# Attention heads on one core: four of twelve weight evictions a unit on ScalarE, the causal mask as a select, the denominators on GpSimd

## What was changed

Of the twelve evictions of a unit's transposed weights, jobs 3, 6, 8 and 10 are done by ScalarE, with a semaphore of their own, at four places in its order; the other eight stay on VectorE. `JOBS`, and with it which job takes whose bank, is not changed. The causal mask on GpSimd, a product with a triangle of ones loaded from memory, is now a select by position without that tile and its load. The addition of 1e-6 to the row totals moves from VectorE (twice a unit, four columns) to GpSimd (once, eight columns), and the reciprocals on VectorE are taken once a unit.

```diff
+        TR_ACT = [3, 6, 8, 10]
+        TR_DVE = [j for j in range(TJ[QT]) if j not in TR_ACT]
+
+        def wait_weights_t(eng, w, jobs):
+            wait(eng, wt_done, w.count(len(TR_DVE), sum(j < jobs for j in TR_DVE)))
+            wait(eng, wta_done, w.count(len(TR_ACT), sum(j < jobs for j in TR_ACT)))
...
@@ take_bank
+                    elif kind0 == "tr" and k0 in TR_ACT:
+                        pe.wait_ge(wta_done, b.count(len(TR_ACT), TR_ACT.index(k0) + 1))
                     elif kind0 == "tr":
-                        pe.wait_ge(wt_done, b.count(12, k0 + 1))
+                        pe.wait_ge(wt_done, b.count(len(TR_DVE), TR_DVE.index(k0) + 1))
...
@@ ScalarE
+                def weights_t(d, job):
...
+                    act.wait_ge(tr_done, w.count(12, job + 1))
+                    if (w + -1).exists():
+                        act.wait_ge(pv_done, (w + -1).count(2, half + 1))
+                    src = place(w, "tr", job)[:, 0:(b - a) * P].rearrange("p (k n) -> p k n", n=P)
+                    act.activation(wt[half][:, a:b, col:col + P], src, ACT.Copy).then_inc(wta_done, 1)
...
-                total(-1, 6); weights_o_hi(-2); sign(0, 1); total(-1, 7); z_upper(-1, 0); exp(0, 0)
-                sign(0, 2); qk_upper(1, 0); sign(0, 3); exp(0, 1); total(0, 0); sign(0, 4)
+                total(-1, 6); weights_o_hi(-2); sign(0, 1); total(-1, 7); z_upper(-1, 0); weights_t(-1, 8); exp(0, 0)
+                sign(0, 2); qk_upper(1, 0); sign(0, 3); weights_t(-1, 10); exp(0, 1); total(0, 0); sign(0, 4)
                 exp(0, 2); qk_upper(1, 1); exp(0, 3); total(0, 1); sign(0, 5); total(0, 2); exp(0, 4)
-                z_upper(-1, 1); sign(0, 6); exp(0, 5); total(0, 3); weights_qk_hi(1); values_t(1, 0)
+                z_upper(-1, 1); sign(0, 6); weights_t(0, 3); exp(0, 5); total(0, 3); weights_qk_hi(1); values_t(1, 0)
                 sign(0, 7); exp(0, 6); values(1, 0); qk_upper(1, 2); values_t(1, 1); total(0, 4)
-                sign(1, 0); weights_v_hi(1); values(1, 1); exp(0, 7); total(0, 5); qk_upper(1, 3)
+                sign(1, 0); weights_v_hi(1); values(1, 1); exp(0, 7); total(0, 5); weights_t(0, 6); qk_upper(1, 3)
...
@@ GpSimd
-                    pool.tensor_tensor(a, a, tri[:, :], ALU.mult).then_inc(mask_done, 1)
+                    pool.affine_select(a, a, [[-1, P]], ALU.is_ge, 0.0, 0, 1).then_inc(mask_done, 1)
...
+                def denominators(d):
...
+                    pool.wait_ge(sum_done, w.count(8, 8))
+                    pool.tensor_scalar(den_eps[:, w.batch, :], den[:, w.batch, :], 1e-6, None,
+                                       ALU.add).then_inc(dene_done, 1)
...
-                mask(0, 1); weights_o_lo(-2); rotation_sum(1, 0); mask(0, 2); weights_v_lo(0)
+                mask(0, 1); weights_o_lo(-2); rotation_sum(1, 0); denominators(-1); mask(0, 2); weights_v_lo(0)
...
@@ VectorE
-                def reciprocals(d, c):
+                def reciprocals(d):
...
-                weights_t(-1, 7); magnitudes(0, 0); rotate(1, K0); negate(0, 0); weights_t(-1, 8)
+                weights_t(-1, 7); magnitudes(0, 0); rotate(1, K0); negate(0, 0); 
                 z_lower(-1, 0); weights_t(-1, 9); magnitudes(0, 1); rotate(1, Q0); negate(0, 1)
-                reciprocals(-1, 1); magnitudes(0, 2); weights_t(-1, 10); weights_t(-1, 11)
+                reciprocals(-1); magnitudes(0, 2); weights_t(-1, 11)
                 negate(0, 2); rotate(1, K1); magnitudes(0, 3); magnitudes(0, 4); negate(0, 3)
                 rotate(1, Q1); weights_t(0, 0); negate(0, 4)
                 magnitudes(0, 5); weights_t(0, 1); negate(0, 5); z_lower(-1, 1); weights_t(0, 2)
-                weights_t(0, 3); magnitudes(0, 6); add_out(-1, 0); negate(0, 6); reciprocals(0, 0)
+                magnitudes(0, 6); add_out(-1, 0); negate(0, 6);
                 add_out(-1, 1); weights_t(0, 4); magnitudes(0, 7); weights_t(0, 5); add_out(-1, 2)
-                weights_t(0, 6); negate(0, 7); add_out(-1, 3)
+                negate(0, 7); add_out(-1, 3)
```

More of the change, by code:

```diff
@@ L428, with heads_block @@
 RAW = 3 * KT * DH + 3
-def heads_block(nc, w_qkv, w_o, acc, xt_hi, xt_lo, ident, raw, raw_o, tri, cos, sin,
-                raw_in, raw_o_in, tri_in, tables_in):
+def heads_block(nc, w_qkv, w_o, acc, xt_hi, xt_lo, ident, raw, raw_o, cos, sin,
+                raw_in, raw_o_in, tables_in):
     QT = S // P
@@ L508, in heads_block @@
         wt_done = sem("a_wt_done")
+        wta_done = sem("a_wta_done")
         dene_done = sem("a_dene_done")
@@ L694, in values @@
                                    ACT.Copy).then_inc(v_done, 1)
+                def weights_t(d, job):
+                    w = u + d
+                    if not w.exists():
+                        return
+                    t = tile_of(job)
+                    half, col = t // 4, t % 4 * P
+                    a = 4 * (job - TJ[t])
+                    b = min(a + 4, t + 1)
+                    act.wait_ge(tr_done, w.count(12, job + 1))
[3 more added lines that the diff above has]
+                    act.activation(wt[half][:, a:b, col:col + P], src, ACT.Copy).then_inc(wta_done, 1)
                 def z_upper(d, c):
@@ L798, in _ @@
             o_lo_of(0)
-            pool.wait_ge(tri_in, 16)
             slot(Unit(0, -1))
@@ L878, in reciprocals @@
                         return
[L879 to L884, removed]
+                    dve.wait_ge(dene_done, w.count(1, 1))
+                    dve.reciprocal(rec[:, w.batch, :], den_eps[:, w.batch, :]).then_inc(rec_done, 1)
                 def z_lower(d, c):
@@ L901, in add_out @@
                         dve.wait_ge(acc_done, (w + -1).count(4, q + 1))
-                    dve.wait_ge(rec_done, w.count(2, q // 2 + 1))
+                    dve.wait_ge(rec_done, w.count(1, 1))
                     for i in range(2):
@@ L985, in value_product @@
                     if part == 0:
-                        pe.wait_ge(wt_done, w.count(12, TJ[4 * c + 4]))
+                        wait_weights_t(pe, w, TJ[4 * c + 4])
                         take_bank(pe, w, "pv", c)
@@ L1742, in build @@
             raw_o = ahead_sb("a_raw_o", [P, D])
-            tri = ahead_sb("a_tri", [P, P])
             cos = ahead_sb("a_cos", [P, S])
@@ L1747, in build @@
             raw_o_in = ctx.enter_context(nc.semaphore("a_raw_o_in"))
-            tri_in = ctx.enter_context(nc.semaphore("a_tri_in"))
             tables_in = ctx.enter_context(nc.semaphore("a_tables_in"))
@@ L1753, in load_first_head @@
                 sp.dma_start(raw_o[:, :], w_o[0]).then_inc(raw_o_in, 16)
-                sp.dma_start(tri[:, :], tri_d).then_inc(tri_in, 16)
                 sp.dma_start(cos[:, :], cos_t).then_inc(tables_in, 16)
@@ L1758, in build @@
             front_block(nc, x, idx, lut, b_o, ident_d, acc, xt_hi, xt_lo, ident, load_first_head)
-            heads_block(nc, w_qkv, w_o, acc, xt_hi, xt_lo, ident, raw, raw_o, tri, cos, sin,
-                        raw_in, raw_o_in, tri_in, tables_in)
+            heads_block(nc, w_qkv, w_o, acc, xt_hi, xt_lo, ident, raw, raw_o, cos, sin,
+                        raw_in, raw_o_in, tables_in)
         back_block(nc, w_in, b_q, b_kv, w_out, b_out, gb, w_fc, w_proj, cos_r, sin_r, out,
```

## The program it belongs to

```python
def _L0_attn_ref(resid_pre, W_Q, W_K, W_V, W_O, b_Q, b_K, b_V, b_O):
    q = jnp.einsum('bpd,hde->bphe', resid_pre, W_Q) + b_Q
    k = jnp.einsum('bpd,hde->bphe', resid_pre, W_K) + b_K
    v = jnp.einsum('bpd,hde->bphe', resid_pre, W_V) + b_V
    q = _apply_rotary(q, cos, sin)
    k = _apply_rotary(k, cos, sin)
    scores = jnp.einsum('bqhd,bkhd->bhqk', q, k) / ATTN_SCALE
    scores = jnp.where(causal[None, None], scores, 0)      # 0, not -inf
    max_v = jnp.max(jnp.abs(scores), axis=-1, keepdims=True)
    sgn = jnp.sign(scores)
    attn_w = sgn * jnp.exp(sgn * scores - max_v)
    attn = attn_w / (jnp.sum(jnp.abs(attn_w), axis=-1, keepdims=True) + 1e-06)
    z = jnp.einsum('bkhd,bhqk->bqhd', v, attn)
    out = jnp.einsum('bqhd,hdm->bqm', z, W_O) + b_O
    return out
```

## The kernel as it stood

| | before |
|---|---|
| time, median of 3 | 1374.12 us |
| the profiled execution's own time | 1373.98 us |
| its span | 1371.7 us |
| TensorE matmul busy | 1227.6 us (89%) |
| VectorE busy | 1060.7 us (77%) |
| GpSimd busy | 983.3 us (72%) |
| ScalarE busy | 842.1 us (61%) |
| mean granted TensorE clock | 0.956 of full speed |

### Profiler output for the unedited kernel

One profiled execution on the slowest core, in us unless ns is written; L12 is line 12 of the kernel. 1 busy time (PEld: TensorE's weight loads), 2 busy tenths in 40 slices (PEclk: granted clock), 3 DMA queues, 4 the chain that ended last, 5 costly groups with the idle time before them and its releaser, 6 DMA issues. The chain is left out here.

```text
span 1371.7 us, 20965 instructions
## 1 busy us (share of the span) xinstructions
PE 1227.6 (89%) x6466; PEld 979.6 (71%) x6466; DVE 1060.7 (77%) x2384; ACT 842.1 (61%) x1692; POOL 983.3 (72%) x930
## 2 busy tenths in 40 slices
PE   1257987899999999999999999999999999856976
PEld 1136875687878777788777778787877778635876
DVE  5984215789888888888888888888888888658633
ACT  2663323777777676777777677777767677725421
POOL 2563325988888888888888888888888887616442
PEclk9977997999999999999999999999999999978788
DMA  5000000000000000000000000000000000020001
GB/s 179 0 1 1 0 1 12 17 1 17 1 17 1 17 16 1 17 1 16 1 16 15 3 17 1 16 1 16 1 16 16 2 5 1 1 96 1 1 16 46
DMA packets 11740, 20.74 MB, mean 15 GB/s; under 512 B 1392, under 2 KB 8048, under 8 KB 11632
## 3 DMA queue, kind: packets, MB, share of 16 engines
q1 hardware_dynamic: 11056, 17.14, 3.9%
q10 hardware_dynamic: 576, 2.26, 0.4%
HBM read 17.30 MB, written 2.10 MB: 14 GB/s over the span
## 5 line engine op out<-in xcount | busy, mean ns | idle before, releaser
L770 POOL TENSOR_TENSOR a_g<-a_g,a_e 128x128 f32<-128x128 f32 (+7 forms) x256 | 365.2, 1427 | 52.2 <-ACT a_e L649 50.3
L640 ACT ACTIVATE a_g<-a_scores 128x128 f32<-128x128 f32 (+7 forms) x256 | 166.0, 649 | 174.5 <-PE a_scores L79 123.6
L991 PE MATMUL a_bank<-a_wt,a_v 128*128 128x512 f32 (+3 forms) x768 | 266.4, 490 | 2.3 <-DVE a_wt L873 1.3
L649 ACT ACTIVATE a_e<-a_e,a_nmax 128x128 f32<-128x128 f32 (+7 forms) x256 | 197.2, 770 | 88.1 <-DVE a_nmax L834 88.1
L873 DVE COPY a_wt<-a_bank 128x512 f32<-128x512 f32 (+3 forms) x384 | 208.9, 551 | 21.8 <-PE a_bank L974 18.4
L991 PEld LDWEIGHTS a_bank<-a_wt,a_v 128*128 128x128 f32 x768 | 139.7, 191 | 101.2 <-issue 80.8
L824 DVE CUSTOM_DVE_ANT_0 a_e<-a_scores,a_g 128x128 f32<-128x128 f32 (+7 forms) x256 | 189.9, 751 | 11.1 <-POOL a_g L762 6.4
L853 DVE SCALAR_TENSOR_TENSOR a_rot_b<-a_bank,a_bias,a_sin 64x512 f32<-64x512 f32 x256 | 192.1, 750 | 3.7
L974 PE MATMUL a_bank<-ident,a_g 128*128 128x128 f32 x1152 | 184.9, 274 | 6.9 <-DVE a_z_lo L892 3.3
L777 POOL TENSOR_TENSOR a_rot_a<-a_rot_a,a_rot_b 128x512 f32<-128x512 f32 x128 | 164.8, 1287 | 24.5 <-DVE a_rot_b L853 24.5
L762 POOL TENSOR_TENSOR a_g<-a_g,a_tri 128x128 f32<-128x128 f32 x256 | 117.5, 459 | 84.9 <-ACT a_g L640 83.9
(11 more groups left out here) (194 smaller groups left out, 2493.7 us busy)
## 6 DMA issues: line engine op xcount, KB each, us to landing
a_raw<-in_w_qkv SPq DMA_DIRECT2D x16, 385.5 KB, 3.0
acc<-in_x SPq DMA_DIRECT2D x4, 512.0 KB, 12.1
a_raw_o<-in_w_o SPq DMA_DIRECT2D x16, 128.0 KB, 3.0
out<-acc SPq DMA_DIRECT2D x8, 256.0 KB, 2.2
f_idx<-in_idx ACTq DMA_DIRECT2D x2, 688.0 KB, 6.7
f_idx<-in_idx ACTq DMA_DIRECT2D x1, 768.0 KB, 9.8
b_w_in<-in_w_in SPq DMA_DIRECT2D x1, 768.0 KB, 4.4
b_w_raw<-in_w_fc SPq DMA_DIRECT2D x1, 640.0 KB, 7.1
```

Of the source, the lines that this page charges most:

```text
L640: act.activation(g[:, j % 4, 0:(j + 1) * P], scores[j % 2][:, 0:(j + 1) * P], ACT.Sign).then_inc(sign_done, 1)
L649: act.activation(r, r, ACT.Exp, bias=nmax[:, w.batch, t:t + 1], scale=1.0).then_inc(exp_done, 1)
L770: pool.tensor_tensor(a, a, e[:, t % 4, 0:(t + 1) * P], ALU.mult).then_inc(mult_done, 1)
L991: last = pe.matmul(bank[:, a:CH], v[:, w.batch, k, :], wt[c][:, k, a:CH], start=(k == 0), stop=(k == 4 * c + 3))
```

## Expected

The prediction took TensorE to bound the heads. From 1374 us it added 70 for thirty late first key projections and 3 for the other moved evictions, less 2 gained at idle edges: 1445 us, range 1424 to 1466.

## Measured

New time over old: 1.0815, so slower.

The changed kernel took 1484.76 us (median of 4 runs, 1483.84 to 1488.34); the kernel before took 1373.64 us beside it. The ratio is 1.0815 with a 95% interval of 1.0795 to 1.0835: slower by 111 us.

The account below looks back on a forecast made before the run.

Parts of the forecast that it names:

- The three other moved evictions: Evictions of jobs 3, 8 and 10 on ScalarE: margins of 0.6 us or more, little cost, 3 us in the sum.
- Gives almost nothing there; only the idle edges could gain: Relieving VectorE and GpSimd in the TensorE-bound heads: only their idle edges gain, 1 to 3 us in all.
- The strongest way to the other side: ScalarE does exp and total before values, or the projection's bank is free; edges alone move, 1372 us; chance of faster 0.03.

## Looking back

### Why the prediction was right on the cause and wrong on the size

The forecast was 1445 us (1424 to 1466), slower because one moved eviction holds a PSUM bank. The direction and the mechanism held; the time, 1484.8 us, is outside the range, and the step that failed is the sum: it had no term for TensorE's clock (30 us as measured), and 3 us for the other moved evictions where one of them cost 12.5 to 14.7.

**Main cause: the eviction of transpose job 6 frees its bank too late (held).** The first key projection of the next slot takes the PSUM bank of job 6, one of the twelve groups of transposed weights of a unit. VectorE emptied it just in time; on ScalarE the copy stands behind the second values copy, the exp of tile 7 and the total of tile 5, and that chain begins with transposes of TensorE itself. The prediction said that it cannot run ahead and put the slip at 2.35 us (its own figures, 715.6 - 713.23, give 2.37). Measured: the projection starts 2.44 us later a slot by the starts (0.14 us after the last transposes before, 2.58 after), 30 x 2.44 = 73 us, against 70 forecast. With job 6 alone put back on VectorE the kernel took 1380.8 us instead of 1484.8; with job 6 alone moved in the kernel before it took 1483.1, and the stall was the same 2.44 us although ScalarE had three evictions fewer to do. With job 6 still on ScalarE but ahead of the values copy, the same work in another order, it took 1384.1: the load of ScalarE is not the cause. The Trainium skill, in "PSUM — Partial Sum Buffer", section "Engine vs sequencer instructions", says that ScalarE's queue is strict first in, first out; the trace agrees, since the copy started at 704.40 us, right behind the total of tile 5, though its transposes had been done since about 701.2.

**The missing term: the clock.** "The projection slips by 2.35 us in every slot" took a stall as lost time only. After 19 of the 30 stalls the granted clock fell to its 1.2 GHz level for a while. The work behind a stall then took 5.65 us instead of 4.05, so each fall costs 1.6 us, and 19 x 1.6 = 30 us. When the gap was shortened from 2.44 to 1.62 us a slot (job 6 one place earlier on ScalarE) the granted clock stayed at 1.00 through the heads, and the kernel took 1429.1 us: of the 56 us that this gave back, 30 x 0.82 = 25 are the gap and the rest the clock. The Trainium skill's "TensorE: Matmul & The Clock Gate", section "Terms", prices time at a lowered clock at that time times the share of pulses left out, here a half. By that rule a mean clock of 0.97 over 800 us of heads, 48 us at half rate, costs 24 us as an estimate; the trace agrees within 2 us, with 14 falls in that stretch at 1.6 us, 22 us.

**"The three other moved evictions ... should cost little; the eviction of job 3 delays the sign of tile 7 ... some tenths a slot": the term (3 us) was mis-sized, and it named the wrong piece.** ScalarE's later pieces are pushed back, as forecast, but what holds TensorE is not the sign: it is the biased copy of the values, whose bank the transposes of job 4 take. The margin that counted was not that of the moved copy but that of the copies behind it. Putting job 3 back as well took the kernel from 1380.8 to 1366.1 us: 14.7 us, of which 12.5 (0.83 us in each pair of slots) show inside the slots (the two profiled executions differ by 13.0 us).

**"Gives almost nothing there; only the idle edges could gain": the gain of 2 us was mis-sized, and its place was wrong.** With jobs 3 and 6 put back and everything else changed (two evictions on ScalarE, the select, the denominators) the kernel took 1366.1 us against 1373.4. A pair of slots took 60.66 us instead of 61.03, so 15 x 0.37 = 6 us come from the middle. TensorE's 199.90 of 200 us busy had hidden that. By the traces 0.28 of the 0.37 us come from the denominators: in the kernel before, the addition of 1e-6 (0.75 us on VectorE) stands ahead of the magnitudes of tile 2, and the scores of tile 4 wait for those. No run moves that addition alone, so this is read, not tested.

The sum as measured: 73 (stall) + 30 (clock) + 12.5 (job 3) - 6 (relief) = 109.5 us, against 111.1.

**"The strongest way to the other side" did not happen**: no slack of VectorE or GpSimd let exp and total run ahead of the values copy, since the order on ScalarE is fixed, and the projection found its bank taken in each of the 30 slots.

### What to carry to other kernels

Before moving an eviction to another engine, find who takes that PSUM buffer next and what stands ahead of the copy on the new engine; if that chain starts at the waiting engine itself, taking other work off the new engine need not shorten it (with three evictions fewer on ScalarE the stall stayed 2.44 us). Then ask the same of every copy that stands behind the moved one. The place in the order decided here over 100 us, with equal work. When a stall on TensorE is forecast, add a term for the clock and give the range room for it, since here the same stall of 2.44 us cost 2.44 us in some slots and 4.0 in others.

### What the runs showed that was not expected

- A stall of 2.4 us each 34 us lowered the granted clock 19 times out of 30 in the changed kernel; the 29 stalls of 1.6 us, with job 6 one place earlier, never did. The length of a stall alone does not decide it: 11 stalls of the same 2.4 us were followed by no fall, nor was the first gap of the kernel with job 6 one place earlier (2.87 us by the starts). What decides it was not shown. In the kernel with job 6 alone moved it fell 23 times, and 73 + 23 x 1.6 = 110 us is again what was measured (109.7).
- The idle column of TensorE is too small for short waits. It shows 2.20 us where the starts show 2.44, and shows 7.1 us for waits that cost 12.5 by the slot lengths. A TensorE row at 99.9% busy (799.32 of 800 us) left room for a gain of 0.5% (1366.1 against 1373.4 us).
- On GpSimd a select by position on 128x128 took 295 ns, the product with a mask tile of that size 459 ns.
- The addition of 1e-6 to 128x4 numbers on VectorE took 0.16 us at one place of the kernel before and 0.75 at another; why was not shown. On GpSimd the same for 128x8 took 0.23 us.
